# Attention query loop of a vision tower: four score groups of 32 columns, stacked bf16 weights, sums over positions on GpSimd

**Profiler page.** How to read it: one execution, slowest core, us unless ns; L and a number is a source line. 1 busy time by engine, 2 the same in 40 slices (tenths; PEclk the granted TensorE clock), 3 DMA queues, 4 the chain that set the end, 5 groups by cost and what they waited for, 6 DMA issues and landing times. The chain is left out here.

```text
span 2833.3 us, 20673 instructions
## 1 busy us (share of the span) xinstructions
PE 2471.3 (87%) x6116; PEld 1071.5 (38%) x6116; DVE 2183.7 (77%) x2352; ACT 810.4 (29%) x1138; POOL 45.7 (2%) x32
## 2 busy tenths in 40 slices
PE   6776899889988988988998896798899999798999
PEld 2322433433343333333334332234344444343443
DVE  2898999899899989989989998995445999753000
ACT  2432432432342243243233323231132000120121
POOL 0000000000000000000000000000000000320000
PEclk8888899999999989999999997998999999999999
DMA  4000000000000000000000000000100000448231
GB/s 160 30 0 0 30 1 0 30 0 0 15 15 0 0 30 0 0 20 11 0 6 24 0 0 0 0 0 0 38 0 1 0 0 0 175 165 317 77 108 52
DMA packets 30190, 92.71 MB, mean 33 GB/s; under 512 B 6096, under 2 KB 17160, under 8 KB 23200
## 3 DMA queue, kind: packets, MB, share of 16 engines
q1 hardware_dynamic: 25264, 65.67, 6.8%
q10 hardware_dynamic: 2304, 16.78, 1.4%
q0 software_dynamic: 2544, 9.44, 0.9%
HBM read 67.76 MB, written 24.12 MB: 32 GB/s over the span
## 5 line engine op out<-in xcount | busy, mean ns | idle before, releaser
L719 DVE TENSOR_TENSOR_SCAN scan_region<-scan_region 128x512 f32<-128x512 f32 x512 | 599.0, 1211 | 13.8 <-ACT scan_region L366 0.9
L427 PE MATMUL ps<-scan_region,ident 128*128 128x512 f32 x1024 | 535.7, 649 | 3.0 <-DVE scan_region L727 3.0
L366 ACT ACTIVATE scan_region<-delta,a_neg 128x512 f32<-128x512 f32 x512 | 340.8, 713 | 618.8 <-DVE scan_region L719 617.8
L427 PE MATMUL ps<-bc,pick_state 96*128 96x512 bf16 x512 | 207.6, 409 | 166.6 <-DVE scan_region L727 152.5
L714 DVE TENSOR_TENSOR scan_region<-du,ps 128x1024 f32<-128x1024 f32 x256 | 312.3, 1220 | 27.9 <-PE ps L427 15.8
L727 DVE TENSOR_TENSOR scan_region<-scan_region,ps 128x1024 f32<-128x1024 f32 x256 | 311.1, 1215 | 12.2 <-DVE route_region L817 3.6
L427 PEld LDWEIGHTS ps<-scan_region,ident 128*128 128x128 f32 x1024 | 214.7, 210 | 182.6 <-issue 159.2
L427 PE MATMUL ps<-mx,up_w 128*128 128x512 f32 x512 | 252.0, 615 | 11.5 <-DVE m_act L747 11.5
L427 PE MATMUL ps<-m_act,down_w 128*128 128x512 f32 x512 | 239.6, 592 | 0.3 <-DVE m_act L752 0.3
L427 PEld LDWEIGHTS ps<-bc,pick_state 96*128 96x128 bf16 x512 | 53.1, 104 | 382.8 <-DVE scan_region L727 265.2
L387 ACT ACTIVATE m_act<-ps 128x512 f32<-128x512 f32 x160 | 95.4, 596 | 310.0 <-PE ps L427 310.0
(11 more groups left out here) (206 smaller groups left out, 2624.3 us busy)
## 6 DMA issues: line engine op xcount, KB each, us to landing
tw<-in_tw_dram SPq DMA_DIRECT2D x16, 1024.0 KB, 12.7
own_w<-mixed ACTq DMA_DIRECT2D x16, 1024.0 KB, 8.2
tw<-own_w SPq DMA_DIRECT2D x16, 1024.0 KB, 7.3
x_in<-in_x_dram SPq DMA_DIRECT2D x15, 1024.0 KB, 5.0
out_dram<-x_in POOLq DMA_DIRECT2D x8, 512.0 KB, 7.7
part_w<-base_part POOLq DMA_DIRECT2D x6, 512.0 KB, 6.6
w_base<-part_w SPq DMA_DIRECT2D x48, 64.0 KB, 4.4
up_w<-in_up_dram SPq DMA_DIRECT2D x1, 2048.0 KB, 10.5
```

The source lines that it names most:

```text
L366: last = A.activation(dA[:, k % 2, i, :], delta[:, c, :], ACT.Exp, scale=a_neg[:, c, n:n + 1])
L427: return nc.tensor.matmul(o, w, x, start=first, stop=last)
L719: last = V.tensor_tensor_scan(hs[:, i, :], dA[:, k % 2, i, :], hs[:, i, :], 0.0, ALU.mult, ALU.add)
```

**Timings so far.**

| what | value |
|---|---|
| time, median of 3 (2828.95 to 2842.71) | 2838.52 us |
| span of the profiled execution, itself one execution | 2833.3 us |
| busy share of the span: TensorE, VectorE, ScalarE, GpSimd | 87%, 77%, 29%, 2% |
| query loop, from the first score to the last sum | about 2165 to 2438 us |
| period of a steady query | 33.3 us |
| spreading products (fp32, two records each), records and busy time | 256, 120.2 us |
| score products (fp32, two records each), records and busy time | 256, 120.7 us |
| a bf16 product with 512 columns elsewhere in the kernel, mean | 409 ns |
| ScalarE's copy of the weights from PSUM, 128x512 | 0.60 us |

**Reference program.**

```python
q, k, v = split(layernorm(h) @ in_proj.T + bias)       # 16 heads of 16 channels
ac = einsum('tbhd,sbhd->bhts', q + r_w_bias, k)        # t: query, s: key, 8 each; b: 512 columns
bd = rel_shift(einsum('tbhd,rhd->bhtr', q + r_r_bias, p))
attn = softmax((ac + bd) / 4, axis=-1)                 # over the 8 keys s
h = h + einsum('bhts,sbhd->tbhd', attn, v) @ out_proj.T + bias
```

**Patch.**

- The scores of key s and chunk c go to the 32 PSUM rows of group s // 2 (`GROUPS` = 4): each product writes 32 output columns of the array instead of 128. The order of the 16 products is changed so that four in a row belong to four groups, and TensorE takes them four at a time, at odd s.
- The normalised weights are split into three bf16 parts (ScalarE copies to bf16, VectorE subtracts what was taken, twice). For each group the three parts are stacked on 96 rows by a product with a bf16 unit matrix, copied to SBUF by ScalarE as bf16, and spread by one bf16 product per key and chunk that adds the three parts. The turn back and the copy are thus done four times per query, one group after another, through one PSUM bank.
- The running sum over keys moves from VectorE to GpSimd, seven additions of 128x1024 per query.
- The softmax's division comes one step earlier on VectorE (s = 2); the two subtractions come at s = 3 and 4; the turns back at s = 4 to 7.

```diff
+    def pair(i):
+        r, c, j = i // (HC * GROUPS), i // GROUPS % HC, i % GROUPS
+        return TWO * j + r, c, j, slice(ROW * j, ROW * (j + 1))
 ...
+            def add_parts(t):                                      # GpSimd
+                for s in range(1, T):
+                    pool.wait_ge(mix_vector.sem, mix_vector.at(t, f"m{s}"))
+                    if s > 1:
+                        pool.wait_ge(mix_pool.sem, mix_pool.at(t, f"a{s - 1}"))
 ...
+                    G.tensor_tensor(mix[:] if s == T - 1 else mix_sum[:], part[:, 0] if s == 1 else mix_sum[:], part[:, s % 3],
+                                    ALU.add).then_inc(mix_pool.sem, 1)
 ...
-                    mm(ps[:, 0, :], heads[:, i, :], prod[:, i % AHEAD, :], i == 0, i == PAIRS - 1).then_inc(score_tensor.sem, 1)
+                    mm(ps[rows, 0, :], heads[:, s % TWO, c, :], prod[:, i % AHEAD, :], i < GROUPS, i >= PAIRS - GROUPS)\
+                        .then_inc(score_tensor.sem, 1)
 ...
-            def turn_back(t):
-                pe.wait_ge(soft_vector.sem, soft_vector.at(t, "w"))
+            def turn_back(t, j):
+                if j:
+                    pe.wait_ge(soft_scalar.sem, soft_scalar.at(t, f"w{j - 1}"))
+                else:
+                    pe.wait_ge(soft_scalar.sem, soft_scalar.at(t, "lo"))
                 for n in range(4):
-                    last = nc.tensor.transpose(ps[:, 1, n * P:(n + 1) * P], s_tok[:, n, :], ident[:])
+                    last = mm(ps[0:PARTS * ROW, 1, n * P:(n + 1) * P], split[:, n, j, :, :].rearrange("p q r -> p (q r)"), identb[:],
+                              True, True)
 ...
-                    last = mm(ps[:, 2 + 2 * (s % 2) + c, :], unheads[:, s * HC + c, :], w_row[:], True, True)
+                    last = mm(ps[:, 2 + 2 * (s % 2) + c, :], unheads[:, s % TWO, c, :], w_row[:, s // TWO, :], True, True)
 ...
-                    if scored is not None:
-                        score(scored, range(s * HC, (s + 1) * HC))
+                    if scored is not None and s % 2:
+                        score(scored, range((s - 1) * HC, (s + 1) * HC))
 ...
-                    if softened is not None and s == 5:
-                        turn_back(softened)
+                    if softened is not None and s >= 4:
+                        turn_back(softened, s - 4)
 ...
-                act.wait_ge(soft_tensor.sem, soft_tensor.at(t, "back"))
 ...
-                nc.scalar.activation(w_row[:], ps[:, 1, :], ACT.Copy).then_inc(soft_scalar.sem, 1)
+                nc.scalar.activation(parts[:, :, 0], s_tok[:].rearrange("p n (j r) -> p n j r", j=GROUPS), ACT.Copy).then_inc(soft_scalar.sem, 1)
+                act.wait_ge(soft_vector.sem, soft_vector.at(t, "rest1"))
+                nc.scalar.activation(parts[:, :, 1], left, ACT.Copy).then_inc(soft_scalar.sem, 1)
+                act.wait_ge(soft_vector.sem, soft_vector.at(t, "rest2"))
+                nc.scalar.activation(parts[:, :, 2], left, ACT.Copy).then_inc(soft_scalar.sem, 1)
+                for j in range(GROUPS):
+                    act.wait_ge(soft_tensor.sem, soft_tensor.at(t, f"back{j}"))
 ...
+                    nc.scalar.activation(w_row[:, j, :], ps[0:PARTS * ROW, 1, :], ACT.Copy).then_inc(soft_scalar.sem, 1)
 ...
+            def split_rest(t, n):                                  # VectorE
+                taken = split[:].rearrange("p n j q r -> p n q j r")[:, :, n]
+                left = rest[:].rearrange("p n (j r) -> p n j r", j=GROUPS)
+                whole = s_tok[:].rearrange("p n (j r) -> p n j r", j=GROUPS) if n == 0 else left
+                dve.wait_ge(soft_scalar.sem, soft_scalar.at(t, ("hi", "mid")[n]))
+                V.tensor_tensor(left, whole, taken, ALU.subtract).then_inc(soft_vector.sem, 1)
 
             def mixing(t, s):
                 dve.wait_ge(mix_tensor.sem, mix_tensor.at(t, f"w{s}"))
 ...
+                if s >= 3:
+                    dve.wait_ge(mix_pool.sem, mix_pool.at(t, f"a{s - 2 if s == 3 else s - 3}"))
 ...
                 V.tensor_tensor(part[:, s % 3], qkv[:, 2 * HC:3 * HC, tok_cols(s)], ps[:, 2 + 2 * (s % 2):4 + 2 * (s % 2), :],
                                 ALU.mult).then_inc(mix_vector.sem, 1)
-                if s:
 ...
-                    V.tensor_tensor(mix[:] if s == T - 1 else mix_sum[:], part[:, 0] if s == 1 else mix_sum[:], part[:, s % 3],
-                                    ALU.add).then_inc(mix_vector.sem, 1)
 ...
-                    if softened is not None and s == 3:
+                    if softened is not None and s == 2:
                         share(softened)
+                    if softened is not None and s in (3, 4):
+                        split_rest(softened, s - 3)
```

More of the change, by code:

```diff
@@ L901, in attention @@
     AHEAD = 8
+    GROUPS = 4
+    PARTS = 3
+    TWO = T // GROUPS
+    ROW = TWO * NH
+    def pair(i):
+        r, c, j = i // (HC * GROUPS), i // GROUPS % HC, i % GROUPS
+        return TWO * j + r, c, j, slice(ROW * j, ROW * (j + 1))
     def sb(name, shape, dt=F32):
@@ L915, in attention @@
     r_r = sb("r_r", [P, HC])
-    heads = sb("heads", [P, PAIRS, P])
-    unheads = sb("unheads", [P, PAIRS, P])
+    heads = sb("heads", [P, TWO, HC, ROW])
+    unheads_f = sb("unheads_f", [PARTS * ROW, TWO, HC, P])
+    unheads = sb("unheads", [PARTS * ROW, TWO, HC, P], BF16)
+    identb = sb("identb_a", [P, P], BF16)
     qkv = sb("qkv", [P, 3 * HC, B * S])
@@ L929, in attention @@
     total = sb("total", [P, 4, NH])
-    w_row = sb("w_row", [P, S])
+    split = sb("split", [P, 4, GROUPS, PARTS, ROW], BF16)
+    rest = sb("rest", [P, 4, P])
+    w_row = sb("w_row", [PARTS * ROW, GROUPS, S], BF16)
     part = sb("part", [P, 3, HC, S])
@@ L938, in attention @@
     pos_scalar = Steps(sem("pos_scalar"), ["p", "rows"])
-    pos_vector = Steps(sem("pos_vector"), ["bq", "gap_w", "p_gap", "gap"])
+    pos_vector = Steps(sem("pos_vector"), ["bq", "identb", "unheads", "gap_w", "p_gap", "gap"])
     norm_tensor = Steps(sem("norm_tensor_a"), ["mean", "var"])
@@ L947, in attention @@
     score_vector = Steps(sem("score_vector"), [f"prod{i}" for i in range(PAIRS)])
-    soft_tensor = Steps(sem("soft_tensor"), ["turn", "back"])
-    soft_scalar = Steps(sem("soft_scalar"), ["exp", "w"])
-    soft_vector = Steps(sem("soft_vector"), ["max", "sub", "sum", "rcp", "w"])
+    soft_tensor = Steps(sem("soft_tensor"), ["turn"] + [f"back{j}" for j in range(GROUPS)])
+    soft_scalar = Steps(sem("soft_scalar"), ["exp", "hi", "mid", "lo"] + [f"w{j}" for j in range(GROUPS)])
+    soft_vector = Steps(sem("soft_vector"), ["max", "sub", "sum", "rcp", "w", "rest1", "rest2"])
     mix_tensor = Steps(sem("mix_tensor"), [f"w{s}" for s in range(T)])
     out_tensor = Steps(sem("out_tensor"), ["out"])
-    mix_vector = Steps(sem("mix_vector"), ["m0"] + [n for s in range(1, T) for n in (f"m{s}", f"a{s}")])
+    mix_vector = Steps(sem("mix_vector"), [f"m{s}" for s in range(T)])
+    mix_pool = Steps(sem("mix_pool"), [f"a{s}" for s in range(1, T)])
     res_vector = Steps(sem("res_vector"), ["res"])
@@ L967, in _ @@
                 (pos_b[:], a["pos_b"]), (o_b[:], a["o_b"]), (r_r[:], a["r_r"]),
-                (heads[:], a["heads"]), (unheads[:], a["unheads"]),
+                (heads[:], a["heads"]), (unheads_f[:], a["unheads"]),
             ):
@@ L972, in _ @@
                 sp.dma_start(dst, src).then_inc(gate_loaded, 16)
+        @block.gpsimd
+        def _(pool):
+            G = nc.gpsimd
+            def add_parts(t):
[3 more added lines that the diff above has]
+                        pool.wait_ge(mix_pool.sem, mix_pool.at(t, f"a{s - 1}"))
+                    if s == T - 1 and (not isinstance(t, int) or t):
+                        pool.wait_ge(out_tensor.sem, out_tensor.at(t - 1, "out"))
+                    G.tensor_tensor(mix[:] if s == T - 1 else mix_sum[:], part[:, 0] if s == 1 else mix_sum[:], part[:, s % 3],
+                                    ALU.add).then_inc(mix_pool.sem, 1)
+            add_parts(0)
+            with pool.Fori(1, T) as t:
+                add_parts(t)
         @block.tensor
@@ L983, in score @@
                         pe.wait_ge(score_scalar.sem, score_scalar.at(t - 1, "s"))
+                    s, c, j, rows = pair(i)
                     pe.wait_ge(score_vector.sem, score_vector.at(t, f"prod{i}"))
-                    mm(ps[:, 0, :], heads[:, i, :], prod[:, i % AHEAD, :], i == 0, i == PAIRS - 1).then_inc(score_tensor.sem, 1)
+                    mm(ps[rows, 0, :], heads[:, s % TWO, c, :], prod[:, i % AHEAD, :], i < GROUPS, i >= PAIRS - GROUPS)\
+                        .then_inc(score_tensor.sem, 1)
             def turn(t):
@@ L991, in turn @@
                 last.then_inc(soft_tensor.sem, 1)
-            def turn_back(t):
-                pe.wait_ge(soft_vector.sem, soft_vector.at(t, "w"))
+            def turn_back(t, j):
[3 more added lines that the diff above has]
+                    pe.wait_ge(soft_scalar.sem, soft_scalar.at(t, "lo"))
```

(57 more changed lines are left out.)

**Forecast.** VectorE, with TensorE nearly as busy, was taken to bound the query loop: 26 us of work, 5 of stalls and 2 idle make 33 us, unchanged; the drain gives back some 5 us, hence 2832 us, range 2797 to 2872.

**After the run.** Slower: a run takes 1.4% more time than it did.

The changed kernel takes 2876.09 us (median of 5, 2871.01 to 2880.36) against 2836.64 us before (median of 5 as well): a ratio of 1.0138, 95% interval 1.0122 to 1.0155. It is slower, and 2876 us lies above the predicted range of 2797 to 2872 us.

A forecast was written before the change was run, and what follows sets the result against it.

The forecast's parts named there:

- What bounds the loop: Query loop of the attention: VectorE busy 32.95 us and TensorE 32.01 us of 33.30 us, so both must become shorter.
- the forecast's own terms: TensorE per query: 16 spreading products, about 15 us, become some 6.6 us in bf16; TensorE falls under 24 us.
- The mechanism: Score products on VectorE, both operands in SBUF, and GpSimd exclude each other: 1.23 us alone, 2.46 us meeting a cast.
- who goes first: Each GpSimd addition overlaps a weighing product (1.21 us), then holds up the next score products 0.85 us: about 5 us per query.
- way to a slower kernel: GpSimd gets hold between each pair's products, all 2.06 us stall VectorE: 39 us per query, 2870 us; slower had chance 0.33.
- A term that was too small: Sum over keys on GpSimd: an addition of 128x1024 estimated at 2.06 us, 14.4 us per query.
- the forecast's own query: Steady query after the change: 26 + 5 + 2 = 33 us, no change in the six steady queries.
- The longer chain: From softmax to spread weights (split, three copies, first turn back, next weighing): VectorE idle about 2 us more per query.
- The drain: End of the query loop, without VectorE's additions: gives back some 5 us, hence 2832 us.

**Why the prediction was wrong.**

**The main cause.** The seven GpSimd additions of a query stall VectorE's score products (both operands in SBUF) by 12.75 us: their busy time went from 11.17 to 23.92 us per steady query. The move took only 7 x 1.225 = 8.6 us of additions off VectorE, which bounds the loop. With GpSimd doing a memset of nearly the same length (2.23 us) in place of each addition, and all else as in the change, the products took 0.74 us each and the kernel 2798 us, 0.9865 of before. With only the sums moved in the kernel before, it took 2856 us, 1.0067. Of the 7.6 us that a query grew by, about 4 us are this move and 3.6 us the rest of the change, which the forecast had put at 3.4 us.

**What bounds the loop: right.** The forecast said that VectorE and TensorE both had to become shorter. TensorE did, from 32.0 to 23.6 us per query, and it was worth nothing while VectorE stayed full: with the sums back on VectorE and the rest of the change kept, TensorE was busy for 22.3 us and the kernel still took 2854 us, 1.0075 of before. That 23.6 us is also what the forecast's own terms give (32.0 - 15 + 6.6) is luck: the spreading products took 5.3 us, not 6.6, and the score products went from 15.1 to 12.5 us, but other products took longer (the output projection's 4.7 us in place of 3.6, the turns back 1.9 in place of 0.6).

**The mechanism: right.** The forecast read from the stage behind the attention that a VectorE product with two operands in SBUF does not share with GpSimd but waits for it to end; a product with one operand in PSUM it took to run beside an addition. Both held: the weighing products (spread weight in PSUM times v in SBUF) stayed at 1.21 us beside the additions. "SBUF — State Buffer" of the Trainium skill (section "Reading the diagram") says that a two-SBUF-input VectorE instruction excludes only a GpSimd one that reads SBUF, for the whole instruction; the trace agrees, since a memset of 2.23 us left all products at 740 to 751 ns and an addition stretched some to 2.84 us.

**The step that failed: who goes first.** The sum said that each addition would run beside a weighing product (1.21 us) and hold up the next score products only for the remaining 0.85 us, about 5 us per query. The runs showed another order. VectorE starts the first product of a pair before GpSimd's wait is over; GpSimd then goes in between the two products, though they are issued back to back; and the second stands for the whole addition, so that a pair takes 3.50 us in place of 1.41. Five of the seven additions of a query cost about 2.1 us in this way; the two that begin beside an instruction with an operand in PSUM cost 1.3 and 1.1 us. Together that is 12.75 us. With one more wait on GpSimd, which starts five of the seven additions behind the pair and so beside a weighing product, as the sum supposed without saying so, a pair took 2.60 us, a query 34.5 to 36.1 us in place of 40.9, and the kernel 2841 us, 1.0023 of before. The forecast had the true order as its way to a slower kernel, at 39 us per query and 2870 us, and gave slower a chance of a third. The trace of before could not show it: there GpSimd never met two such products in a row.

**A term that was too small.** The addition was put at 2.06 us, half of the 4.12 us of one twice as wide. It takes 2.35 us. The row it was taken from is a subtraction with one operand in bf16, so it is not shown whether the width or the kind of instruction makes the difference.

**Two sums that do not come out of their terms.** Seven times 0.85 us are 6.0 us, not 5, so the forecast's own query is 34 us, not 33. And its way to a slower kernel, with every addition stalling VectorE for its whole length, comes to 26 + 14.4 + 2 = 42.4 us per query, not 39, so the range ended too low by its own terms. That 39 us lies near the measured 40.9 us is in part luck, as two of the seven additions stall only in part.

**The longer chain: right.** The weights now pass a split into three bf16 parts, three copies and a first turn back before the next weighing product, and VectorE's idle time there was put at 2 us per query; it is 2.35 us. With the sums left on VectorE it was 2.27 us, which with 1.33 us more of VectorE work, the two subtractions, makes up the 3.6 us by which a query grew in that kernel.

**The drain: wrong.** The end of the loop, where no query is scored any more, was to give back 5 us. From the last score copy to the last sum the loop took 45.8 us before and 45.3 us after. VectorE no longer bounds there: it waited 7.1 us for TensorE's spreading products and 4.4 us for GpSimd's sums, against 1.8 us in all before.

**The sum with the measured terms.** 33.0 us less 8.6 of additions, plus 1.4 of subtractions and 12.75 of stall, are 38.5 us of VectorE work; with 2.35 us idle that makes 40.9 us, the measured period. Five steady periods of 7.5 us more make 37 us, and the span grew by 36. The forecast counted six such queries, and put 33 us for each.

**What to carry to other kernels.**

Before work moves from VectorE to GpSimd, sort VectorE's instructions by where their operands lie: those with two SBUF operands did not run beside a GpSimd addition that reads SBUF (a product of 0.74 us took 2.84 us), so the time moved is not time won unless enough one-operand or PSUM work stands beside it. Then ask where GpSimd will be let in: a semaphore that fires at the head of a run of two-operand instructions puts the whole GpSimd instruction on VectorE's path (a pair of 3.50 us in place of 1.41), and one that fires at its end, with a one-operand or PSUM instruction to follow, hid half of it here (2.60 us). An engine that is nearly as busy as the bottleneck gives nothing when it alone is made faster: with TensorE's 32.0 us down to 22.3 us and VectorE as full as before, the query got no shorter.

**What the runs showed of the hardware that was not expected.**

- Two VectorE instructions issued back to back do not keep GpSimd out: in a pair of 3.50 us, the GpSimd addition ran between the two (0.75 us for the first, 2.84 us for the second).
- Products with 32 output columns in four groups overlap, in fp32 too: eight records of about 1.05 us each fit into 1.90 us (third line below). Before, two products (recorded as four) took 1.88 us with 128 columns; with memsets in place of the additions, four (recorded as eight) took 1.08 us at a granted clock of 1.00, which is 2.4 GHz, and in the kernel after 1.90 us where the clock was 0.51, about 1.2 GHz:

```profile
2265.77 1.88 PE L977 MATMUL ps<-prod,heads 128*128 128x512 f32 x4
```

```profile
2363.61 1.08 PE L1011 MATMUL ps<-prod,heads 128*32 128x512 f32 x8
```

```profile
2301.41 1.90 PE L1011 MATMUL ps<-prod,heads 128*32 128x512 f32 x8
```

  "TensorEngine Tiling (Array Packing)" of the Trainium skill (section "Theoretical Speedup") gives up to 4x for a dimension of at most 32; by these rows it is 2 x 1.88 / 1.08 = 3.5x at the full clock.
- TensorE's granted clock was lower where the engine stood idle more: 1.00 in a steady query of before; 0.75 after, where the engine stands idle for 10.8 us ahead of each query's first turn back and runs the products behind it at 0.51. This is a small part of the loss. The first turn back and the spreading products behind it took 0.66 and 1.06 us at 0.50; the next ones in the same query took 0.42 and 0.60 us at 1.00:

```profile
2344.20 0.42 PE L1011 MATMUL ps<-identb_a,split 128*96 128x128 bf16 x4
2344.46 0.60 PE L1011 MATMUL ps<-w_row,unheads 96*128 96x512 bf16 x2
```

  That is, by an estimate from these rows, 0.7 of the 2.35 us for which VectorE stands idle, out of the 7.6 us by which the query grew.
